# Moving the shared expert out of the causal layer into the routing stage

### What is the reference?

```python
h = _L0_tok_ref(x, ...)                          # four layers of banded attention and FFN
h = h + _L0_attn_ref(_layernorm(h), ...)         # causal attention
h = h + _L0_ffn_ref(_layernorm(h), ...)
# in _L0_ffn_ref:
scores = jax.nn.sigmoid(x @ gate_weight.T)
topk_score, topk_ids = jax.lax.top_k(scores.T, capacity)        # capacity 1024
xg = x[topk_ids]
gate = jax.nn.silu(jnp.einsum('ecd,efd->ecf', xg, Wg))
up = jnp.einsum('ecd,efd->ecf', xg, Wu)
out = jnp.einsum('ecf,edf->ecd', gate * up, Wd) * topk_score[..., None]
y = jnp.zeros((n, d)).at[topk_ids.reshape(-1)].add(out.reshape(-1, d))
shared = jax.nn.silu(x @ Ws_g.T) * (x @ Ws_u.T) @ Ws_d.T        # hidden width 384
return y + shared
```

### Which lines change?

The causal layer no longer computes the shared expert. Its turn stores the normalised tokens a second time, transposed, to `xT_d`, and stores the residual `hout` alone to the output. Routing computes the shared expert in 16 groups of 512 tokens: PE's part is cut into steps, and three steps stand ahead of each of the search's 30 sums, others between the parts of the list building, and the rest ahead of the first expert's transposes. ACT computes silu and copies the up product and the down result out of PSUM; POOL multiplies and adds for groups 0 to 9, DVE for 10 to 15. The group reads its 512 output rows back, adds, and stores them. The list's summing matmul writes its result over all 128 partitions, and POOL copies it to the index tile, so it no longer passes DRAM. In the tower, the loads of the next layer's weights wait for matmuls where they waited for copies, and the FFN weights are loaded in two parts inside the last turn. The cut diff:

```diff
+POOL_GROUPS = 10
+SEARCH_FILL = 3
...
+        xT_d = nc.dram_tensor("xT_d", [P, 2, N], F32, kind="Internal").ap()
...
-            if h == 2 and K:
-                ph.wait(pe, "y" if causal else "r2", K.s, K.it, 0)
+            if h == 1 and K and causal:
+                ph.wait(pe, "ex", K.s, K.it, 0)
+            if h == 2 and K and not causal:
+                ph.wait(pe, "r2", K.s, K.it, 0)
...
-            if B:
-                pe_up(ph, pe, B, G, F, UP_BEGIN)
             if K:
                 pe_project(ph, pe, K)
+            if B and F:
+                ph.wait(pe, "mx", F.s, F.it)
...
             if B:
                 pe_logits(ph, pe, B)
-                pe_up(ph, pe, B, G, F, UP_REST)
                 pe_scores_T(ph, pe, B)
-                pe_shared_down(ph, pe, B, V)
...
-                ph.wait(act, "tb", s, B.it, 0)
-                table(ph, B, 0, ACT.Silu)
-                for f in range(FSC):
-                    ph.wait(act, "sh_ps", s, B.it, 2 * f + 1)
-                    ph.inc(nc.scalar.activation(flat_pT(s)[:, f * S:(f + 1) * S], up_bank(s, 2 * f), ACT.Silu), "sg", s)
...
-                table(ph, B, 1, ACT.Exp)
...
-                for f in range(FSC):
...
-                    ph.inc(nc.vector.tensor_tensor(flat_pT(b)[:, (FSC + f) * S:(FSC + f + 1) * S],
-                                                   flat_pT(b)[:, f * S:(f + 1) * S], up_bank(b, 2 * f + 1), ALU.mult),
...
-                ph.inc(nc.vector.tensor_tensor(flat_tok(att[b]), bank[1 - b][0][:, 0:2 * D], flat_tok(hout[b]), ALU.add), "y", b)
...
+                    def next_ffn():
+                        tok.wait_apart(sp, "w1_ps", 1, it + 1, None, c_in, 48)
+                        load_ffn_part(l + 1, w1, "w1")
+                        tok.wait_apart(sp, "w2_ps", 1, it + 1, None, c_in, 48)
+                        load_ffn_part(l + 1, w2, "w2")
...
+                        ph.wait_apart(sp, "h1T", s, B.it, None, c_in, 48)
+                        ph.inc(sp.dma_start(xT_d[:, :, rows], nT[s][:]), "n_st", s)
...
+            def load_x(q):
+                if q >= 2:
+                    sp.wait_ge(sgate_ps, FSC * (q - 1))
+                    sp.wait_ge(sup_ps, FSC * (q - 1))
+                sp.dma_start(shx[q % 2][:], xT_d[:, :, q * HALF:(q + 1) * HALF]).then_inc(sx_in[q % 2], 16)
...
+            for q in range(SG):
+                if q + 2 < SG:
+                    load_x(q + 2)
+                store_rows(q)
+                if q + 2 < SG:
+                    load_rows(q + 2)
+                if q in (3, 6):
+                    weights(q // 6, q // 6)
...
+        def shared_products(eng, vec_eng, q):
+
+            for f in range(FSC):
+                v = q * FSC + f
+                eng.wait_ge(ssilu, v + 1)
+                eng.wait_ge(scopy, v + 1)
+                if q >= 2 and f == 0:
+                    eng.wait_ge(sdown_ps, SROWS * (q - 1))
+                vec_eng.tensor_tensor(shh[q % 2][:, f, :], shs[v % 2][:], shu[v % 2][:], ALU.mult).then_inc(sprod, 1)
+
+        def shared_sum(eng, vec_eng, q):
+            eng.wait_ge(sycp, 2 * q + 2)
+            eng.wait_ge(sr_in[q % 2], 16 * (q // 2) + 16)
+            vec_eng.tensor_tensor(shr_res[q % 2][:], shy[q % 2][:], shr_res[q % 2][:], ALU.add).then_inc(sadd, 1)
...
+                nc.gpsimd.tensor_tensor(idx[u][:], ids_i[u][:], none[:], ALU.add).then_inc(idx_ok[u], 1)
...
+            for q in range(POOL_GROUPS + 1):
+                if q < POOL_GROUPS:
+                    shared_products(pool, nc.gpsimd, q)
+                if q:
+                    shared_sum(pool, nc.gpsimd, q - 1)
...
+                    nc.scalar.activation(shs[v % 2][:], ps_g[v % 2][:], ACT.Silu).then_inc(ssilu, 1)
+                    act.wait_ge(sup_ps, v + 1)
+                    nc.scalar.copy(shu[v % 2][:], ps_u[v % 2][:]).then_inc(scopy, 1)
...
+            def shared_steps():
+
+                for q in range(SG + 1):
+                    for f in range(FSC if q < SG else 0):
...
+                        nc.tensor.matmul(g[:], ws1[:, 0, gate], x[:, 0, :], start=True, stop=False)
+                        yield
+                        if v >= 2:
+                            pe.wait_ge(scopy, v - 1)
+                        nc.tensor.matmul(u[:], ws1[:, 1, up], x[:, 1, :], start=True, stop=False)
+                        yield
+                        nc.tensor.matmul(g[:], ws1[low, 1, gate], x[low, 1, :], start=False, stop=True).then_inc(sgate_ps, 1)
+                        nc.tensor.matmul(u[:], ws1[top, 0, up], x[top, 0, :], start=False, stop=True).then_inc(sup_ps, 1)
+                        yield
+                    for r in range(SROWS if q else 0):
+                        if r == 0:
+                            pe.wait_ge(sprod, FSC * q)
...
+                                                    shh[(q - 1) % 2][:, f, r * P:(r + 1) * P], ws2[:, f, :],
+                                                    start=(f == 0), stop=(f == FSC - 1))
+                        last.then_inc(sdown_ps, 1)
+                        yield
...
+            pe.wait_ge(sw_in, 32)
             for k in range(30):
+                shared_work(SEARCH_FILL)
                 pe.wait_ge(cnt_ok, k + 1)
                 nc.tensor.matmul(ps_cnt[:, 0:1], same[:], cnt[:], start=True, stop=True).then_inc(tot_ok, 1)
+            shared_work(5)
...
             for u in U:
+                shared_work(8)
                 ids(0, u)
+                shared_work(1)
                 ids_sum(0, u)
+            shared_work((SG + 1) * (FSC * 3 + SROWS))
```

More of the change, by code:

```diff
@@ L539, in pe_up @@
                     ph.wait(pe, "qk", G.s, G.it)
-                if f == 5 and ph is not tok:
-                    ph.wait(pe, "ex", s, B.it)
-                nc.tensor.matmul(up_bank(s, f), w1[:, f % 2, up_cols(ph, f)], nT[s][:, f % 2, :], start=True, stop=False)
+                nc.tensor.matmul(up_bank(s, f), w1[:, f % 2, up_cols(f)], nT[s][:, f % 2, :], start=True, stop=False)
             for f in range(0, FC, 2) if steps is UP_REST else ():
                 for i, rows in ((0, slice(D64, P)), (1, slice(0, D64))):
-                    last = nc.tensor.matmul(up_bank(s, f + i), w1[rows, 1 - i, up_cols(ph, f + i)], nT[s][rows, 1 - i, :],
+                    last = nc.tensor.matmul(up_bank(s, f + i), w1[rows, 1 - i, up_cols(f + i)], nT[s][rows, 1 - i, :],
                                             start=False, stop=True)
-                    ph.inc(last, "w1_ps" if ph is tok else "sh_ps", s)
+                    ph.inc(last, "w1_ps", s)
         def pe_down(ph, pe, B, slices):
@@ L641, in tensor_causal @@
                 ph.wait(pe, "ot", K.s, K.it)
-            if B:
-                pe_up(ph, pe, B, G, F, UP_BEGIN)
             if K:
                 pe_project(ph, pe, K)
+            if B and F:
+                ph.wait(pe, "mx", F.s, F.it)
+            if B and not F:
+                ph.wait(pe, "ex", 1 - B.s, B.it, B.s)
+            if B and not K:
+                ph.wait(pe, "sT", 1 - B.s, B.it, B.s)
             if B:
                 pe_logits(ph, pe, B)
-                pe_up(ph, pe, B, G, F, UP_REST)
                 pe_scores_T(ph, pe, B)
-                pe_shared_down(ph, pe, B, V)
             if K:
@@ L699, in act_h1 @@
             ph.wait(act, "h1T_ps", K.s, K.it)
+            if ph is not tok:
+                ph.wait(act, "n_st", K.s, K.it, 0)
             ph.inc(nc.scalar.copy(nT[K.s][:], bank[K.s][1][:]), "h1T", K.s)
@@ L1459, in load_back, with load_ffn_part, load_ffn_rows @@
                     sp.dma_start(vec[:], a["vec"][bass.ds(l, 1), 4 * D:7 * D].to_broadcast([P, 3 * D])).then_inc(w_back, 16)
+                def load_ffn_part(l, dst, key):
+                    sp.dma_start(dst[:], a[key][bass.ds(l, 1)].rearrange("o p c n -> (o p) c n")).then_inc(w_ffn, 16)
                 def load_ffn(l):
-                    for dst, key in ((w1, "w1"), (w2, "w2")):
-                        sp.dma_start(dst[:], a[key][bass.ds(l, 1)].rearrange("o p c n -> (o p) c n")).then_inc(w_ffn, 16)
+                    load_ffn_part(l, w1, "w1")
+                    load_ffn_part(l, w2, "w2")
+                    load_ffn_rows(l)
+                def load_ffn_rows(l):
                     sp.dma_start(vec2[:], a["vec"][bass.ds(l, 1), 7 * D:9 * D].to_broadcast([P, 2 * D])).then_inc(w_ffn, 16)
@@ L1524, in layer @@
                     half(new(1, it + 3, 1), new(0, it + 3, 1), new(1, it + 2, 0), new(0, it + 2, 0),
-                         turn(1, it + 1, n + 1, l))
-                    load_ffn(l + 1)
+                         turn(1, it + 1, n + 1, l), next_ffn)
+                    load_ffn_rows(l + 1)
                 load_qk(0)
@@ L1550, in _ @@
                 sp.wait_ge(w_back, 32 * (L + 1))
+                sp.wait_ge(w_ffn, 64 * (L + 1))
                 for s in ST:
@@ L1653, in sync_half @@
                         ph.inc(sp.dma_start(sd[:, rows], sT[s][:]), "s_st", s)
```

(144 more changed lines are left out.)

59 lines of the change are left out of this document (20 added, 39 removed).

### Where does the old version spend its time?

How to read it: one execution, slowest core, us unless ns; L and a number is a source line. 1 busy time by engine, 2 the same in 40 slices (tenths; PEclk the granted TensorE clock), 3 DMA queues, 4 the chain that set the end, 5 groups by cost and what they waited for, 6 DMA issues and landing times. The chain is left out here.

```text
span 4998.5 us, 115949 instructions
## 1 busy us (share of the span) xinstructions
PE 4692.5 (94%) x39756; PEld 3623.3 (72%) x39756; DVE 3694.6 (74%) x8998; ACT 2656.7 (53%) x5788; POOL 1162.9 (23%) x1094
## 2 busy tenths in 40 slices
PE   5999999999999999999999999789999946999998
PEld 4777777788887788887778888567777733666665
DVE  7888887788887788887778888589999854343432
ACT  2666666666666666666666666445555511111111
POOL 3333321121121112111122221100000002454543
PEclk8999999999999999999999999899999967999999
DMA  6555555545545544455544445345444411333332
GB/s 136 114 114 114 113 109 106 111 99 104 105 101 103 114 99 98 101 106 106 113 100 101 98 98 106 76 95 111 105 106 105 103 53 34 82 73 90 71 92 46
DMA packets 1258912, 488.49 MB, mean 98 GB/s; under 512 B 1062350, under 2 KB 1245446, under 8 KB 1258790
## 3 DMA queue, kind: packets, MB, share of 16 engines
q1 hardware_dynamic: 1231046, 450.02, 41.3%
q0 software_dynamic: 27744, 36.92, 4.5%
HBM read 162.41 MB, written 60.28 MB: 45 GB/s over the span
## 5 line engine op out<-in xcount | busy, mean ns | idle before, releaser
L689 ACT ACTIVATE pT<-banks 128x384 f32<-128x384 f32 x1920 | 861.2, 499 | 303.3 <-PE banks L472 296.4
L918 DVE TENSOR_REDUCE mx<-banks 128x4 f32<-128x768 f32 x768 | 719.3, 950 | 199.7 <-PE banks L439 199.7
L1176 POOL TENSOR_TENSOR rstd<-ve,half 128x2 f32<-128x2 f32 x288 | 215.9, 750 | 2480.6 <-DVE ve L824 2480.6
L392 PE MATMUL banks<-maskb,eyeb 128*128 128x384 bf16 (+1 forms) x2048 | 639.8, 312 | 50.9 <-DVE mx L922 19.7
L439 PE MATMUL banks<-qkT 128*128 128x192 bf16 (+2 forms) x3840 | 636.2, 249 | 0.0
L472 PE MATMUL banks<-qkT 128*128 128x192 bf16 (+2 forms) x3840 | 618.9, 247 | 0.6 <-ACT banks L692 0.5
L556 PE MATMUL banks<-w,pT 128*128 128x192 f32 x3072 | 554.6, 331 | 0.0
L556 PEld LDWEIGHTS banks<-w,pT 128*128 128x128 f32 x3072 | 492.9, 190 | 42.4 <-issue 21.9
L542 PE MATMUL banks<-nT,w 128*128 128x256 f32 x1920 | 476.7, 385 | 17.3 <-DMA b<-in_b 7.7
L750 ACT ACTIVATE pT<-banks,b 128x256 f32<-128x256 f32 x768 | 293.8, 481 | 328.9 <-PE banks L545 328.9
L370 PE MATMUL banks<-wqk,hTa 97*128 97x384 f32 (+1 forms) x1280 | 450.4, 494 | 8.4 <-DMA wqk<-in_wqkv 7.0
(11 more groups left out here) (243 smaller groups left out, 9105.9 us busy)
## 6 DMA issues: line engine op xcount, KB each, us to landing
hcur<-hbuf SPq DMA_DIRECT2D x160, 192.0 KB, 2.5
resid<-hbuf SPq DMA_DIRECT2D x160, 192.0 KB, 2.5
amb<-am_d SPq DMA_DIRECT2D x130, 192.0 KB, 3.0
hbuf<-hout SPq DMA_DIRECT2D x128, 192.0 KB, 2.0
exp_wg<-in_ewg SPq DMA_DIRECT2D x16, 768.0 KB
exp_wu<-in_ewu SPq DMA_DIRECT2D x16, 768.0 KB
exp_wd<-in_ewd SPq DMA_DIRECT2D x16, 576.0 KB
xs<-xr SPq DMA_DIRECT2D x32, 272.0 KB, 2.2
```

The costliest lines, as they stand in the source:

```text
L392: nc.tensor.matmul(part(dst), eyeb[:], part(mask), start=True, stop=ph is not tok)
L689: ph.inc(nc.scalar.activation(pT[s][:, h % NPT, :], keys_bank(ph, s, h)[:, 0:SCOLS], ACT.Exp, scale=SCALE), "p", s)
L918: last = nc.vector.tensor_reduce(mx[s][:, :, at].rearrange("p t h -> p h t"), src[:, :, 0:SCOLS].rearrange("p h (t k) -> p h t k", t=T), A ...
```

### How long did it take before?

| | before |
|---|---|
| time, median of 3 | 4996.29 us (4989.03 to 4998.8) |
| profiled execution | 5000.32 us, span 4998.5 us |
| PE, DVE, ACT, POOL busy | 94%, 74%, 53%, 23% |
| causal layer | about 3265 to 4035 us |
| first count of the search | 4044.60 us |
| first gather issued on POOL | 4167.21 us |
| first gate or up matmul of an expert | 4178.57 us |

### What happened to the run time?

New time over old: 1.0256, so slower.

| | before | after |
|---|---|---|
| time, median | 4997.55 us (4989.03 to 5000.52) | 5124.29 us (5121.47 to 5127.81) |
| ratio to before | | 1.0256, 95% interval 1.0243 to 1.0269 |
| first residual addition of the causal layer | 3284.9 us | 3277.1 us |
| last one | 4019.5 us | 4038.9 us |
| mean causal turn (their difference / 31) | 23.70 us | 24.57 us |

A forecast was written before the change was run, and what follows sets the result against it. It took DVE to bound the causal turn and PE's shared-expert work to bound routing up to the first expert: 4996 - 85 - 5 - 7 + 85 = 4984 us, range 4940 to 5026.

The forecast's parts named there:

- PE falls to about 16.5 us, so DVE becomes the bound: Causal layer: without the shared expert DVE limits the turn, saving 2.5 to 3 us each, 85 us taken in all.
- The turn was also taken as 24 us: Causal layer before the change: a turn takes about 24 us, from 32 turns between 3265 and 4035 us.
- The other side that the prediction named: Causal layer: without PE filler, dependences hold the turn at 22.5 us; 48 us gained, ending at 5021 us; slower overall 0.31.
- the 21 to 21.5 us that DVE's load had promised: Causal turn after the change: DVE 20.0 us busy, plus the short gaps between its instructions.
- 85 us lost net: Routing: first expert starts about 222 us after the search begins instead of 134; 88 us lost, 3 returned.
- 186 us in 134 us: Routing: the 16 shared-expert groups need 186 us of PE, while the window they fill lasts only 134 us.
- 3 x 0.86 = 2.58 us: Routing: one of the 48 blocks costs three row-split pairs of 0.86 us each at full clock, 2.58 us.
- terms that were taken by estimate: Routing up to the first expert: about 20 us for sums and lists, 6 for first weights, 10 of waits.
- The experts, forecast 3 us shorter: Experts after routing: 3 us returned, since the first expert's clock is already up.
- the token layers: Layer boundaries before the causal layer: earlier loads of FFN and projection weights gain about 7 us.
- From the last addition to the first count: End of the causal layer: the shorter last turn gives about 5 us.
- The list's way without DRAM: Routing: the list's direct way to POOL is hidden behind the shared expert's work; no gain counted.

### Why was the prediction wrong?

The prediction said 4984 us; the kernel took 5124.29 us. The main cause: the shared expert had cost next to nothing where it was. Its 6.7 us of PE per causal turn stood mostly in waits that PE has anyway. With it left out of the whole program the kernel took 15 us more, not less, and its turn went from 23.70 to 24.57 us. Part of what it was worth there was that it kept the clock up: with unread matmuls in its place the turn took 23.07 us, so at full clock leaving it out gained about 0.6 us a turn, not 2.5 to 3. In routing the same work is on the path: the old causal layer with the new routing took 115 us more than before.

**The step that failed: "PE falls to about 16.5 us, so DVE becomes the bound", 85 us gained.** It subtracted busy time from two nearly full engines and took the fuller one that was left as the limit. But PE at 97% was not a queue of independent work. A ring runs through the turn: statistics on DVE, root on POOL, shift on DVE, normalisation on ACT, transposes on PE, first scores on PE, maximum on DVE. From DVE's reciprocal of the router scores to its first maximum of the next turn it took 5.5 us before and 6.0 us after, while DVE had 1.8 us less to do in it. Of the 6.7 us taken from PE, 5.0 us came back as idle time in the turn looked at (3.4 us for the router scores, 1.6 us for the normalised rows). The steady 97% before hid these waits, because the shared expert's matmuls sat in them. When the transposes were moved behind the next turn's first scores, with the same work, the kernel was 50 us faster than the changed one, which shows that this order, not DVE's load, held a good part of the turn. The turn was also taken as 24 us where it is 23.70; with that alone put right the same bound would have given 68 to 84 us.

**What the prediction left out: the clock.** It took the full clock for granted in the causal layer. Once PE was nearly idle for some 6 us of each turn, its granted clock fell to 0.50 there (0.86 over the layer), that is from 2.4 to 1.2 GHz, and the first scores of the next turn, which the ring needs, started at half speed: 3.4 us from the transposes to DVE's maximum instead of 2.0. Ten matmuls a turn that nothing reads brought the clock back to 1.00 and the time down by 45 us. This is why the turn grew beyond 23.70 us. The Trainium skill says in "TensorE: Matmul & The Clock Gate", What's actually happening, that "the default state is throttled, and activity releases the throttle". This trace agrees: the granted clock was 0.50 where PE had been idle and 1.00 again after it had worked without a gap.

**The other side that the prediction named, a turn held at 22.5 us by its dependences and 5021 us in the end,** had the right mechanism and too small a size: the turn was held at 24.6 us, 1.5 us of it by the clock (23.07 us with it kept up). Only with order and clock both mended did it come to 22.2 us, still above the 21 to 21.5 us that DVE's load had promised.

**Routing: 85 us lost net, measured 112 here and 115 with the old causal layer.** The mechanism was right: more PE work than its window holds, 186 us in 134 us as forecast. The term was under-sized: 205 us for the 16 groups. A block of gate and up products was priced at 3 x 0.86 = 2.58 us from matmuls of the experts, which all use 64 rows of the array in pairs; the shared expert's blocks alternate between 128 rows and 64, and take up to 2.97 us (4251.85 - 4248.88), 8.7 us for the three of a group instead of 7.7. The down product of a group takes 4.1 us instead of 3.9. That makes 12.8 us a group instead of 11.6, 19 us in all. In the trace the matmuls next to a change of shape are 0.1 to 0.2 us longer than the others. "TensorEngine Tiling (Array Packing)" of the Trainium skill, Key Properties, says that changing the tiling mode drains the engine; the longer matmuls agree with it, though no run here tried uniform shapes. From first count to first expert it took 248 us where 222 were forecast. The other 7 us lie in terms that were taken by estimate: PE idle 7 us for the first weights instead of 6 and 14 us later on instead of 10, and 22 us instead of 20 for sums, tables and transposes, some of them below full clock (0.54 from 4200 to 4210 us). The experts, forecast 3 us shorter, were 1.8 us shorter. That the groups could not hide was foreseen; the search also became slower by them, 105.5 us from first to last count instead of 70.5, as each sum waits behind three steps of the groups on PE.

**Small terms that held**: the token layers, where only the earlier weight loads are new, ended 7.8 us earlier (7 forecast); over all profiles the first causal addition starts at 3277.1 to 3280.6 us with these loads and at 3284.9 and 3289.4 us without. From the last addition to the first count it took 6.5 us less (5 forecast; 4 to 7 us less over the profiles). The list's way without DRAM changed nothing to be seen: the first gather was issued at 4236.7 us, and PE was at work on the groups until 4301 us.

### What carries over to other kernels?

Before taking work off an engine that shows 97%, ask of each piece of it what the engine would do instead: find the wait that stands behind it in program order and what ends that wait. If it ends at the same time without the work, the work was free, and moving it to a place where it is on the path costs its full time. Then look at what an idle TensorE costs beyond the idle time: the next matmuls run at the clock that the gap leaves behind, and a few that nothing reads can be cheaper than the gap.

### What did the runs show of the hardware?

Unread matmuls paid for themselves: ten more matmuls of 128x256 in f32 per turn made the kernel 45 us faster, since they kept the granted clock at 1.00.

Some DVE instructions that start while one of POOL runs get no further until it ends. During the search POOL multiplies two tiles of 128x512 f32 while DVE combines 128x1 integers (start us, us):

```profile
4074.25 1.27 POOL L1832 TENSOR_TENSOR exp_hid<-shr_s,shr_u 128x512 f32<-128x512 f32 x1 [1.92 <-ACT shr_u L1904]
```

```profile
4073.81 1.28 DVE L1932 TENSOR_SCALAR_CACHE_REDUCE sel_junk<-sel_sc,sel_cand 128x1024 f32<-128x1024 f32 x1
4075.01 0.08 DVE L1932 DVE_READ_ACCUMULATOR sel_junk<-sel_sc,sel_cand 128x1 f32 x1
4075.01 0.52 DVE L1939 TENSOR_TENSOR sel_above<-sel_cand,sel_bits 128x1 int32<-128x1 int32 x1
```

The DVE instruction takes 0.52 us and ends at 4075.53, one hundredth after POOL's (4075.52); in the kernel before, it took 0.154 us. The count with its single input keeps its 1.28 us under the same POOL instruction. "SBUF — State Buffer" of the Trainium skill, section "SBUF: two separate sides", describes a port pair that the two engines share, held for a whole instruction, and needed by DVE when it has two SBUF inputs or runs in a 2-port perf mode. The trace agrees for the two-input instruction and for the count. In the search it cost nothing, since PE sets the pace. In the list building, where DVE is on the chain, a one-hot comparison that met POOL took 3.35 us instead of 2.28, and a multiplication of a 128x2048 bf16 tile 2.17 us instead of 0.75. That one has a single tile as input, and no run shows in which mode it ran.
